# Linear attention on 32-row and 32-column array tiles, with q and k halves transposed side by side

## The diff under test

- The float16 halves of q and k are laid out as a high row and a low row (no repeats, no zeros). One DMA transpose then places head 4b+i at partitions 32i to 32i+31 of block b.
- The scores take three products a head (high by high, low q by high k, high q by low k) on 32 rows, four heads side by side in the row groups; the order of heads in the banks changes.
- GpSimd adds the transposed halves of q (`q_joined`) in place of the transpose on TensorE; VectorE's `q_decayed` works on that sum in place and stands just ahead of the first probs.
- The state product uses 32x32 pieces of `state`; ScalarE's `heads_state` is gone. The output goes over the four score banks, in a rotated order, so it waits for all four probs. `state_added` stands one projection later and waits for the square.
- Rows of Wo and of the norm weight are loaded in the rotated order.

```diff
-                sp.dma_start_transpose(qkst[:, m], qks[:, m].rearrange("p h a d -> p (h a d)"))
+                    wait(sp, "scores_done", b, 1, 0)
+                    if m == 0:
+                        wait(sp, "qT_joined", b, 1, -1)
+                    sp.dma_start_transpose(qkT[:, m].rearrange("p l b c -> p (l b) c"),
+                                           qks[:, m].rearrange("p l n -> p (l n)")).then_inc(S[name], 16)
...
-                    nc.scalar.activation(qks[:, m, :, 0:2 + m:1 + m, :], src.unsqueeze(2).to_broadcast([P, H, 2, DH]),
-                                         ACT.Copy).then_inc(S["qk_hi"], 1)
-            def heads_state(t):
...
-                    nc.scalar.activation(stateD[head, :, head], state[head, :].rearrange("p (g e) -> p g e", g=HG),
-                                         ACT.Copy).then_inc(S["stateD_ready"], 1)
+                    nc.scalar.activation(qks[:, m, 0], qk[:, b.par, m * E:(m + 1) * E], ACT.Copy).then_inc(S["qk_hi"], 1)
...
+            def q_joined(t):
+
+                wait(pool, "qST", t, 16, 16)
+                wait(pool, "inter_done", t, 1, -1)
+                nc.gpsimd.tensor_tensor(qTd, qkT[:, 0, 0], qkT[:, 0, 1], ALU.add).then_inc(S["qT_joined"], 1)
...
-            def q_transposed(t):
-
-                wait(pe, "rot_step", t, 4, 4)
-                wait(pe, "veR_ready", t, 1, 0)
-                for g in range(HG):
-                    last = nc.tensor.transpose(sbank[0][:, g * P:(g + 1) * P],
-                                               qk[:, t.par, g * P:(g + 1) * P], ident)
-                last.then_inc(S["qT_done"], 1)
...
-                    last = nc.tensor.matmul(sbank[SCORES[g]][:, j * P:(j + 1) * P], qkst[0:96, 1, h, :],
-                                            qkst[0:96, 0, h, :], start=True, stop=True)
+            def head_out(b, i):
+
+                return sbank[i][rows32((i - b) % 4), 0:P]
+
+            def scores(t):
+
+                wait(pe, "qST", t, 16, 16)
+                wait(pe, "kST", t, 16, 16)
+                wait(pe, "sq_ready", t, 1, 0)
+                wait(pe, "state_ready", t, 1, 0)
+                wait(pe, "veR_ready", t, 1, 0)
+                for b in range(HG):
+                    for l, m in ((0, 0), (0, 1), (1, 0)):
+                        for i in range(HG):
+                            last = nc.tensor.matmul(sbank[i][:, b * P:(b + 1) * P], qkT[rows32(i), 1, l, b, :],
+                                                    qkT[rows32(i), 0, m, b, :], start=l + m == 0, stop=l == 1)
                 last.then_inc(S["scores_done"], 1)
+            def values(t):
+
+                wait(pe, "P_ready", t, 4, 4)
+                for b in range(HG):
+                    for i in range(HG):
+                        h = 4 * b + i
+                        last = nc.tensor.matmul(head_out(b, i), v[:, t.par, h * DH:(h + 1) * DH], weighed[i][:, b, :],
+                                                start=t.n == 0, stop=True, skip_group_check=True)
                 last.then_inc(S["av_done"], 1)
 
             def earlier_values(t):
 
                 wait(pe, "qTd_ready", t, 1, 0)
-                wait(pe, "stateD_ready", t, 4, 0)
-                wait(pe, "sq_ready", t, 1, 0)
-                for g in range(HG):
-                    last = nc.tensor.matmul(p_av[:, g * P:(g + 1) * P], stateD[:, g, :], qTd[:, g, :],
-                                            start=g == 0, stop=False, skip_group_check=True)
+                wait(pe, "state_ready", t, 1, 0)
+                wait(pe, "P_ready", t, 4, 4)
+                for b in range(HG):
+                    for i in range(HG):
+                        last = nc.tensor.matmul(head_out(b, i), state[rows32(i), b * DH:(b + 1) * DH], qTd[rows32(i), b, :],
+                                                start=True, stop=False, skip_group_check=True)
                 last.then_inc(S["inter_done"], 1)
...
+            def state_added(t):
+
+                wait(pe, "vd_ready", t, 1, 1)
+                wait(pe, "sq_ready", t, 1, 1)
...
-                if t.n > 0:
-                    q_transposed(t)
                 if b.n > 1:
                     for n in range(3):
                         projection(b, n)
                         if n == 0:
                             factors_spread(u)
 
-                if t.n > 0:
-                    earlier_values(t)
-                scores(t, 0)
-                scores(t, 1)
-                scores(t, 2)
+                scores(t)
                 projection(b, 3)
...
                 projection(b, 4)
...
+                if t.n > 0:
+                    earlier_values(t)
+                values(t)
                 projection(b, 5)
+                state_added(t)
                 projection(b, 6)
...
-                wait(dve, "qT_done", t, 1, 0)
-                nc.vector.scalar_tensor_tensor(qTd.rearrange("p g c -> p (g c)"), sbank[0], ppp,
-                                               qdec.rearrange("p g c -> p (g c)"), ALU.mult,
-                                               ALU.mult).then_inc(S["qTd_ready"], 1)
+                wait(dve, "qT_joined", t, 1, 0)
+                nc.vector.scalar_tensor_tensor(qTd, qTd, ppp, qdec, ALU.mult, ALU.mult).then_inc(S["qTd_ready"], 1)
```

More of the change, by code:

```diff
@@ L95, in build @@
         area2 = sb("area2", [P, 3 * KB * E], F32)
-        qks = area2[:, 2048:4096].bitcast(F16).rearrange("p (m h a d) -> p m h a d", m=2, h=H, a=4)
-        qkst = area2[:, 4096:6144].bitcast(F16).rearrange("p (m h c) -> p m h c", m=2, h=H)
+        qks = area2[:, 2048:3072].bitcast(F16).rearrange("p (m l n) -> p m l n", m=2, l=2)
+        qkT = area2[:, 3072:4096].bitcast(F16).rearrange("p (m l b c) -> p m l b c", m=2, l=2, b=HG)
+        qTd = area2[:, 4096:4608].rearrange("p (g c) -> p g c", g=HG)
         qk = area2[:, 0:2048].rearrange("p (r n) -> p r n", r=2)
@@ L102, in build @@
         pair_c = sb("pair_c", [P, 2 * E], F32)
-        qTd = pair_c[:, 0:E].rearrange("p (g c) -> p g c", g=HG)
         rt = pair_c[:, 0:E]
@@ L115, in build @@
         state = sb("state", [P, P], F32)
-        stateD = sb("stateD", [P, HG, P], F32)
         kvs = sb("kvs", [P, P], F32)
@@ L166, in build @@
         proj = [pb("proj0"), pb("proj1")]
-        sbank = [pb("sbank0"), pb("sbank1"), pb("sbank2")]
-        p_av, p_ffn, p_wo = pb("p_av"), pb("p_ffn"), pb("p_wo")
-        SCORES = [1, 2, 0, 1]
+        rows4 = ctx.enter_context(nc.psum_tensor("rows4", [P, HG * 512], F32))[:]
+        sbank = [rows4[:, i * 512:(i + 1) * 512] for i in range(HG)]
+        p_av = sbank[3]
+        p_ffn, p_wo = pb("p_ffn"), pb("p_wo")
+        heads_out = rows4.rearrange("p (i n) -> p i n", i=HG)[:, :, 0:P]
+        dmask4 = dmask.rearrange("p (b i) c -> p i b c", i=HG)
         flips = {1: [sbank[1], sbank[2], p_av, p_ffn], 3: [sbank[1], sbank[2], p_av, p_ffn]}
@@ L179, in build @@
             "synT0", "synT2", "syn_flip", "syn_flat1", "syn_flat3", "x_flip", *(f"outT{q}" for q in range(4)),
-            "ident_loaded", "ident16_ready", "rot_loaded", "b_loaded", "bb_loaded", "rows_loaded", "tables_loaded", "dmask_loaded", "wo_loaded", "constants", "stack_zero",
+            "ident_loaded", "ident16_ready", "rot_loaded", "b_loaded", "bb_loaded", "rows_loaded", "tables_loaded", "dmask_loaded", "wo_loaded", "constants",
             "qkv_abs", "row_ready", "row_top", "row_all", "qkv_scale", "qkv_whi0", "qkv_whi1", "qkv_whi2", "qkv_wlo",
@@ L185, in build @@
             "qkv_done", "z_done", "qkv_out", "z_out", "rot_step", "vd_ready", "beta_added", "xnb_ready",
-            "qT_done", "qTd_ready", "qk_hi", "qk_lo", "qST", "kST", "scores_done", "P_ready", "inter_done", "av_done",
+            "qT_joined", "qTd_ready", "qk_hi", "qk_lo", "qST", "kST", "scores_done", "P_ready", "inter_done", "av_done",
             "aT_ready", "factor_step", "diag_ready", "factors_spread", "an_ready", "ah_ready", "al_ready", "sq_ready", "kv_done", "ss_done", "veR_ready", "rstdR_ready", "wo_done", "att_added",
-            "sq_sum", "kvs_ready", "stateD_ready", "state_ready",
+            "sq_sum", "kvs_ready", "state_ready",
             "guess_step", "guess_ready", "sum1", "sum2", "sum3", "nt_step", "w_out", "seg_done", "top_step",
@@ L259, in load_wo @@
             def load_wo():
-                load(rmsw, rms_w, "wo_loaded")
-                load(wo_in, Wo.rearrange("(b p) n -> p b n", p=P), "wo_loaded")
+                for k in range(4):
+                    for chunks, first in ((slice(k, 4), 32 * k), (slice(0, k), P * (4 - k))):
+                        n = chunks.stop - chunks.start
+                        if n:
+                            rows32 = slice(32 * k, 32 * k + 32)
+                            load(wo_in[rows32, chunks, :], bass.AP(Wo.tensor, first * E, [[E, 32], [160 * E, n], [1, E]]), "wo_loaded")
+                            weights = bass.AP(rms_w.tensor, first % P * KB + first // P, [[KB, 32], [32 * KB + 1, n]])
```

(99 more changed lines are left out.)

## The program it belongs to

```python
def step(kv, qkv):
    qi, ki, vi = qkv
    inter = jnp.einsum('bhcd,bhde->bhce', qi * q_decay[None, :, :, None], kv)
    scores = jnp.einsum('bhcd,bhsd->bhcs', qi, ki) * dmask[None]
    intra = jnp.einsum('bhcs,bhse->bhce', scores, vi)
    kv_new = r_C[None, :, None, None] * kv + jnp.einsum('bhcd,bhce->bhde', ki * k_decay[None, :, :, None], vi)
    return (kv_new, inter + intra)
...
attn = attn.transpose(0, 2, 1, 3).reshape(B, T, E)
attn = _rms_norm(attn, rms_w)
return attn @ Wo
```

## Where the time went without the edit

| what | value |
|---|---|
| time, median of 3 runs | 966.49 us (965.68 to 966.95) |
| span of the profiled execution | 964.9 us |
| TensorE (PE) busy | 920.8 us, 95% |
| VectorE (DVE) busy | 846.3 us, 88% |
| GpSimd (POOL) busy | 755.3 us, 78% |
| ScalarE (ACT) busy | 586.6 us, 61% |
| DMA | 111.08 MB, 322,371 packets |
| chain that ended last | PE 89%, DVE 6% |

### Its profile

How to read it: one execution, slowest core, us unless ns; L and a number is a source line. 1 busy time by engine, 2 the same in 40 slices (tenths; PEclk the granted TensorE clock), 3 DMA queues, 4 the chain that set the end, 5 groups by cost and what they waited for, 6 DMA issues and landing times.

```text
span 964.9 us, 19094 instructions
## 1 busy us (share of the span) xinstructions
PE 920.8 (95%) x6823; PEld 488.0 (51%) x6823; DVE 846.3 (88%) x2290; ACT 586.6 (61%) x778; POOL 755.3 (78%) x655
## 2 busy tenths in 40 slices
PE   5848999999999999999999999999999999999986
PEld 2424655555555555554555555455555545555544
DVE  6879989988888998888899888888988888898897
ACT  6789646666555566655556666555666655566562
POOL 1546888887888888888888888988888898888863
PEclk9978999999999999999999999999999999999999
DMA  9887854664654466466547546544564664456532
GB/s 333 259 202 121 143 86 86 114 112 97 120 101 97 86 112 114 96 120 107 98 85 108 119 90 121 113 98 87 99 121 93 116 118 101 85 93 121 99 77 55
DMA packets 322371, 111.08 MB, mean 115 GB/s; under 512 B 308448, under 2 KB 308704, under 8 KB 321504
## 3 DMA queue, kind: packets, MB, share of 16 engines
q1 hardware_dynamic: 318432, 102.42, 54.9%
q10 hardware_dynamic: 3840, 7.41, 2.1%
HBM read 24.34 MB, written 8.39 MB: 34 GB/s over the span
## 4 chain that ended last, share of the span: by engine, by line
PE 89%; DVE 6%; SPq 1%; DMA 1%; issue 1%; ACT 0%; ACTq 0%; POOL 0%; DVEq 0%; POOLq 0%
PE proj L969 47%; PE p_ffn L1104 10%; PE p_ffn L1074 10%; PE p_wo L1118 8%; PE p_av L1039 3%; PE sbank L1030 3%; PE p_av L1050 3%; PE sbank L977 1%; DMA area<-in_L_attn_Wk_dram 1%; PE sbank L1165 1%; SPq L280 1%; DVE cand L1489 1%; SPq L275 1%; PE p_ffn L1090 1%; DVE area L1589 0%
## 5 line engine op out<-in xcount | busy, mean ns | idle before, releaser
L969 PE MATMUL proj<-wqkv,xT 128*128 128x512 f16 x1152 | 261.6, 385 | 0.0
L969 PE MATMUL proj<-wsynT,xT 128*128 128x512 f16 x1024 | 240.3, 383 | 4.6 <-DMA wsynT<-xrn 2.4
L969 PEld LDWEIGHTS proj<-wqkv,xT 128*128 128x128 f16 x1152 | 112.5, 99 | 127.8 <-issue 6.0
L969 PEld LDWEIGHTS proj<-wsynT,xT 128*128 128x128 f16 x1024 | 95.5, 98 | 107.3 <-issue 6.1
L761 POOL TENSOR_TENSOR hl<-area,hl 128x2048 f16<-128x2048 f32 x31 | 128.5, 4145 | 4.1 <-ACT hl L561 4.1
L473 ACT ACTIVATE area<-area 128x1024 f16<-128x1024 f32 x64 | 64.1, 1049 | 104.2 <-POOL area L719 104.2
L1074 PE MATMUL p_ffn<-woutT,area 128*128 128x512 f16 x480 | 109.3, 378 | 0.0
L1489 DVE MAX8 cand<-area 128x8 f32<-128x128 f32 x512 | 107.8, 278 | 1.1
L1104 PE MATMUL p_ffn<-woutT,area 128*128 128x512 f16 x480 | 108.6, 379 | 0.0
L1379 DVE SCALAR_TENSOR_TENSOR area<-proj,c,gb 128x512 f32<-128x512 f32 x128 | 92.2, 741 | 5.3 <-PE proj L969 5.3
L766 POOL TENSOR_TENSOR ahl<-pair_a,ahl 128x512 f16<-128x512 f32 x32 | 37.1, 1158 | 74.9 <-DVE area L1589 70.0
(11 more groups left out here) (253 smaller groups left out, 1818.3 us busy)
## 6 DMA issues: line engine op xcount, KB each, us to landing
xrn<-in_L_attn_x_dram SPq DMA_DIRECT2D x32, 256.0 KB, 3.3
out_dram<-pair_b SPq DMA_DIRECT2D x29, 256.0 KB, 2.0
woutT<-in_L_ffn_W_syn_dram ACTq DMA_DIRECT2D x2, 1024.0 KB, 10.9
area<-in_L_ffn_W_syn_dram ACTq DMA_DIRECT2D x2, 1024.0 KB, 11.9
woutT<-in_L_ffn_W_out_dram SPq DMA_DIRECT2D x2, 1024.0 KB, 7.1
area<-in_L_attn_Wq_dram ACTq DMA_DIRECT2D x1, 1024.0 KB, 7.0
area<-in_L_attn_Wk_dram ACTq DMA_DIRECT2D x1, 1024.0 KB, 9.5
area<-in_L_attn_Wv_dram ACTq DMA_DIRECT2D x1, 1024.0 KB, 11.6
```

Of the source, the lines that this page charges most:

```text
L969: last = nc.tensor.matmul(bank, xT[:, b.par, k, :], w, start=m == 0, stop=m == len(pairs) - 1)
```

## On the chip

The kernel now needs 2.1% more time.

The changed kernel takes 986.21 us (985.76 to 987.53) against 966.09 us (964.98 to 966.95) for the kernel before: a ratio of 1.021 with a 95% interval of 1.0197 to 1.0224. It is slower by 20 us.

What follows compares the result with a forecast made beforehand. TensorE hardly waits in a step of about 28 us, but an equally long VectorE and GpSimd loop decides: 0.3 us a step over 31 steps, about 9 us, giving 957 us, range 940 to 982, despite about 1.0 us a tile saved on TensorE.

Steps and rivals of the forecast that it cites:

- moves behind the selection: VectorE's decay of q, placed after the selection; the forecast gave this move no extra length of its own.
- the attention output comes about 0.6 us later: State product now stands between the fourth weighed score and the values, delaying the attention output by about 0.6 us.
- the square had about 1 us to spare: ScalarE's square of the attention output was in time for GpSimd at 499.36 us, with about 1 us to spare.
- a gain of 0.3 us a step on this loop: Loop over VectorE and GpSimd, also feeding TensorE and ScalarE's square: 0.3 us a step won, 31 steps, about 9 us.
- GpSimd's work ahead of the sum of squares: ScalarE loses block-diagonal copies and half the q and k copies, bringing GpSimd's earlier work forward by up to 1 us.
- A second term: First steps and the end: no loss or gain of their own; the step's gain was counted for 31 steps.
- 20 ns forecast: Scores on TensorE: 48 products on 32 rows, four row groups side by side, about 20 ns each, 0.95 us, from 1.25 us.
- The 0.3 us put down for changes of tile shape: TensorE: an estimated 0.3 us given back for more changes between full and small tiles.
- its four terms: TensorE, per tile: transposes 0.6 us gone, state product 1.06 to 0.5 us, scores 1.25 to 0.95 us, 0.3 us back.
- The way to the other side: 32-row score products don't overlap: 3.7 us instead of 1.25, step grows about 1.2 us, about 1,003 us; slower given 0.28.
- the second loop: VectorE and GpSimd, through selection and weighed scores, as long as TensorE's step of about 28 us; said to decide.
- The join of q fits into idle time: GpSimd's new join of q was to fit into a GpSimd idle.

## Review

### Why the prediction was wrong

The prediction was 957 us, faster with a chance of 0.62, and a range of 940 to 982 us; measured were 986.21 us.

**Main cause.** VectorE's decay of q now reads both its tensors from SBUF, the memory of most of the kernel's tensors, while GpSimd reads SBUF too, and takes 1.37 us instead of 0.74 us. It stands directly ahead of the weighed scores, on a loop over VectorE, TensorE, ScalarE and GpSimd that had just become the longest. With the decay at the same place but reading a bank of PSUM, where TensorE writes its products, the changed kernel took 967.09 us instead of 986.21 us: the slow operand alone is worth 19.1 us, nearly all of the 20.1 us. With the whole path of q put back (transposed by TensorE, decayed from PSUM at the start of a step, no join) and the rest of the change kept, it took 962.24 us, 0.4% less than the kernel before (0.3% to 0.5%).

The slow decay is not the only loss. Against the kernel before, the profiled execution with the PSUM decay is 7.2 us shorter in the 27 later steps and 7.7 us longer ahead of them and at the end. The changed kernel is 9.2 us longer in those steps and 9.5 us outside them.

**The step that failed.** The prediction said that the decay "moves behind the selection", that the attention output comes about 0.6 us later and that the square had about 1 us to spare, leaving a gain of 0.3 us a step on this loop. It priced the move as if the decay kept its length. Counted from the start of VectorE's selected hidden values (L1541 before, L1524 after, the first long operation of a step), the square ended 18.77 us into the step before and 20.09 us after: 1.3 us later. GpSimd's work ahead of the sum of squares, forecast to come forward by up to 1 us, came forward by 0.3 us. That used up the spare time. GpSimd's sum of squares, at 19.83 us before, moved to 20.17 us, and the step grew from 28.04 to 28.37 us instead of shrinking.

With the PSUM decay the forecast of the step holds: the square ended at 19.46 us, 0.7 us later than before, GpSimd's earlier work came forward by 0.8 us, and the step took 27.74 us, 0.30 us less than before. That the 0.6 us fit is in part luck. The prediction tied them to the state product behind the fourth weighed score, but only 0.26 us were added there; 0.67 us were added between VectorE's large comparison and that score, where the decay now stands, and 0.24 us were won ahead of them. With the slow decay the 0.67 us became 1.30 us.

A second term was put at nothing: the prediction multiplied the gain of a step by 31 and left the first steps and the end as they were. The 7.7 us lost there are why even the PSUM decay gives 967 us and not the 957 us that were forecast.

**What the old place had hidden.** These are the lines of one step before, then of one step after:

```profile
479.53 2.75 DVE L1541 SCALAR_TENSOR_TENSOR area<-area,c 128x2048 f32<-128x2048 f32 x1
...
482.21 0.74 DVE L1385 SCALAR_TENSOR_TENSOR pair_c<-sbank,c,qdec 128x512 f32<-128x512 f32 x1
...
484.54 4.08 POOL L761 TENSOR_TENSOR hl<-area,hl 128x2048 f16<-128x2048 f32 x1
...
487.81 2.97 DVE L1589 SCALAR_TENSOR_TENSOR area<-area,c 128x2048 f32<-128x2048 f32 x1
```

```profile
489.56 2.75 DVE L1524 SCALAR_TENSOR_TENSOR area<-area,c 128x2048 f32<-128x2048 f32 x1
...
494.33 4.08 POOL L760 TENSOR_TENSOR hl<-area,hl 128x2048 f16<-128x2048 f32 x1
...
497.42 3.15 DVE L1572 SCALAR_TENSOR_TENSOR area<-area,c 128x2048 f32<-128x2048 f32 x1
```

Before, the decay (L1385) ran ahead of the large comparison on VectorE (L1589, 128x2048, two SBUF reads), whose end was set by GpSimd: it ended 2.16 us after GpSimd's low half of the hidden values (L761), as it does in the changed kernel (L1572 after L760). Time saved ahead of it is mostly lost again: it ended 11.25 us into the step before and 11.01 us after, 0.24 us for 0.74 us of work moved away. Behind it the decay counted nearly in full. That it cost little at the old place is read from these rows; no run moved the PSUM decay alone.

**What was right.** On TensorE the change goes the way that was forecast: 18 ns for a score product (20 ns forecast) and 0.52 us a tile for the state product (0.5 us). The 0.3 us put down for changes of tile shape rested on no row; a change back from small tiles measured 0.10 us. The saving itself was smaller. With the transposes put back the step was 27.78 us and 82% of the chain was TensorE's; taking their 0.44 us off, its own work would be about 27.3 us, an estimate, 0.7 us less than before (1.0 us forecast; its four terms add up to 1.16 us). The forecast used busy times, in which a group's last products overlap the next group: in the chain of waits the transposes took 0.44 us and not 0.6 us, the state product 0.89 us before and 0.43 us with the transposes put back, the scores 0.90 and 0.78 us. The way to the other side that was named, row groups that don't overlap, did not happen; with the prediction's own terms it would have cost 1.6 us a step and given about 1,017 us, not 1,003 us. That the second loop decides was right as well. The join of q fits into idle time: without it the kernel took 984.81 us, with the same step.

**What stays smaller.** The step of the second tile and the next one lost 5.2 us of the 18.7 us of span. In the second tile's step VectorE's large comparison began 1.0 us after GpSimd's low half of the hidden values and took 5.22 us; before it began 0.2 us ahead and took 2.35 us, and GpSimd waited instead. With the path of q put back those two steps took 58.13 us (58.00 us before, 63.15 us changed), with the PSUM decay 62.13 us: so this loss comes with the path of q, and only 1.0 us of it with the slow decay. It is not the join by itself either: without it those two steps took 63.10 us, with VectorE's comparison 0.06 us behind GpSimd's low half and 6.16 us long. Which piece of the path tips the order there was not isolated, nor were the 3.5 us at the end.

### What to carry to other kernels

Before an operand moves from PSUM to SBUF, ask what GpSimd does at that moment: VectorE's operation on two SBUF tensors can wait for it (1.37 us here), and the same operation on a PSUM operand did not (0.74 us). When an engine has been relieved, follow the second longest loop piece by piece with its spare time, and count what is put behind its last wait in full. An operation can be cheap where a later one waits anyway, and dear behind that wait. Look at the first steps and the end by themselves: a gain counted from the steady step says nothing of them.

### What the runs showed of the hardware

A VectorE operation on two SBUF tensors and a GpSimd operation that reads SBUF held each other up, in either order. In a steady step of the changed kernel the decay begins while GpSimd is in a 128x512 operation (L687) and lasts 1.37 us. In the last tile it begins first, and then it takes 0.74 us and GpSimd's L765, 1.16 us in the steady step, takes 1.54 us:

```profile
950.59 0.74 DVE L1371 SCALAR_TENSOR_TENSOR area<-area,c,qdec 128x512 f32<-128x512 f32 x1
950.81 1.54 POOL L765 TENSOR_TENSOR ahl<-pair_a,ahl 128x512 f16<-128x512 f32 x1 [2.29 <-DVE area L1572]
```

A larger case is in the second tile's step of the changed kernel, where GpSimd's low half of the hidden values came first and VectorE's large comparison second:

```profile
93.87 4.08 POOL L760 TENSOR_TENSOR hl<-area,hl 128x2048 f16<-128x2048 f32 x1
...
94.87 5.22 DVE L1572 SCALAR_TENSOR_TENSOR area<-area,c 128x2048 f32<-128x2048 f32 x1
```

and of the kernel before, where the comparison did:

```profile
92.69 2.35 DVE L1589 SCALAR_TENSOR_TENSOR area<-area,c 128x2048 f32<-128x2048 f32 x1
...
92.91 6.08 POOL L761 TENSOR_TENSOR hl<-area,hl 128x2048 f16<-128x2048 f32 x1 [1.90 <-ACT hl L561]
```

Whoever came first ran at full speed, and the other grew by nearly all that was left of the first: the comparison by 2.87 us (5.22 against 2.35 us) with 3.08 us of GpSimd's operation left, the low half by 2.00 us (6.08 against 4.08 us) with 2.13 us of the comparison left. The Trainium skill, "SBUF — State Buffer", section "Who interferes with whom", says: "A DVE instruction with two SBUF inputs contends with a GpSimd instruction that reads SBUF". The same section of the Trainium skill calls such contention an exclusive lock and says that issue order decides who blocks. The traces here agree with both: the decay took 0.74 us where it came first and 1.37 us where it came second. The same section of the Trainium skill says that VectorE with at most one SBUF input stays clear of GpSimd outside its two-port modes. The decay from PSUM agrees: it took 0.74 us while GpSimd was in the same 128x512 operation.
